# A xLSTM layer and a routed attention layer in one kernel: new order of the prologue, experts chosen by a sort, the last projection in pieces

## The diff under test

It does three things. The prologue is put in another order: the gate matmuls, exponentials and tanh of sequence 1 are issued while VectorE works on the recurrence of sequence 0, the scans and reciprocals of sequence 1 are spread over the steps of sequence 0's router, and the first query and key projection goes to a score bank (`ps_s[0]`), so that it can be issued ahead of the masks. The choice of experts uses VectorE's `max` (the eight largest of a row, sorted) and `max_index` (their places) for each of the two token tiles, and compares the first two places with the experts' numbers, instead of two rounds of maximum, comparison and exclusion; one step of the gates falls away. The projection of the last sequence is issued in pieces between the last transposes and values; the other sequences keep theirs.

```diff
@@ -16,9 +17,8 @@
 SCALE = float(DH) ** -0.5
-BELOW = -3.0e38
 NSMALL = 11
-TOP_STEPS = 16
+TOP_STEPS = 7
 LAST = B * PAIRS - 1
...
@@ -204,7 +204,7 @@
             for e in range(NE):
-                pool.memset(rev[:, e:e + 1], float(NE - e)).then_inc(s["consts"], 1)
+                pool.memset(expert[:, e:e + 1], e).then_inc(s["consts"], 1)
             pool.memset(goh[:, :], 0.0).then_inc(s["consts"], 1)
@@ -268,13 +268,14 @@
             input_times_z(0)
+            pool.wait_ge(s["c_ready"], 1)
+            input_times_z(1)
             rsqrt(rms, ms, "ms_ready", "rms_ready", 0)
             rsqrt(rs2, ve2, "ve2_ready", "rs2_ready", 0)
             rsqrt(rs3, ve3, "ve3_ready", "rs3_ready", 0)
             pool.wait_ge(s["w_small"], 16 * NSMALL)
             pool.wait_ge(s["xhT_ready"], 1)
             tokens_in(0)
-            input_times_z(1)
             rsqrt(rs1, ve1, "ve1_ready", "rs1_ready", 2)
@@ -408,19 +409,26 @@
             output_z(0)
+            normed_t(1)
+
+            act.wait_ge(s["sf_ready"], 4)
+            forget_input(1)
+            act.wait_ge(s["n_ready"], 1)
+            act.wait_ge(s["ez_ready"], 1)
+            input_exp(1)
+            act.wait_ge(s["dn_ready"], 1)
+            output_z(1)
             hidden_tokens(0)
-            normed_t(1)
-            forget_input(1)
-            input_exp(1)
-            routed_t(0)
-            output_z(1)
             act.wait_ge(s["w_small"], 16 * NSMALL)
             act.mul(k_b[:, :], k_b[:, :], SCALE).then_inc(s["kb_ready"], 1)
+            routed_t(0)
             router_hidden_t(0)
             gate_exp(0)
+            act.wait_ge(s["kb_ready"], 1)
+            act.wait_ge(s["qk_ps"], 1)
+            act.activation(k_m[0][:, :], ps_s[0][:, T:2 * T], ACT.Identity, bias=k_b[:, 0:1],
+                           scale=SCALE).then_inc(s["k_ready"], 1)
             choices_t(0)
-            act.wait_ge(s["kb_ready"], 1)
-            k_evac(0, 0)
             hidden_tokens(1)
@@ -473,13 +481,16 @@
+            def forget_chunk(q, k):
+                dve.reciprocal(s_f[:, k * 64:(k + 1) * 64], e_f[:, k * 64:(k + 1) * 64]).then_inc(s["sf_ready"], 1)
+
             def forget_chunks(q, first):
                 if first == 0:
                     dve.wait_ge(s["th_ready"], q + 1)
                     dve.tensor_scalar(e_f[:, :], e_f[:, :], 1.0, None, ALU.add).then_inc(s["sfa_ready"], 1)
                     dve.wait_ge(s["sfa_ready"], q + 1)
                 for k in range(first, first + 2):
-                    dve.reciprocal(s_f[:, k * 64:(k + 1) * 64], e_f[:, k * 64:(k + 1) * 64]).then_inc(s["sf_ready"], 1)
+                    forget_chunk(q, k)
@@ -570,31 +581,36 @@
-            def choose(rank, q):
-                if rank == 0:
-                    dve.wait_ge(s["lg_ready"], q + 1)
-                lg3, eq3 = tile2(lg[:, :]), tile2(eq[:, :])
-                o = tile2(goh[:, :])[:, :, rank * NE:(rank + 1) * NE]
-                steps[0] = 6 * rank
-                top = best[:, 2 * rank:2 * rank + 2]
-                step(dve.tensor_reduce(top, lg3, AX.X, ALU.max), q)
-                step(dve.tensor_tensor(eq3, lg3, bc(top, NE), ALU.is_equal), q)
-                step(dve.tensor_tensor(eq3, eq3, over_tiles(rev[:, :]), ALU.mult), q)
-                step(dve.tensor_reduce(hit[:, :], eq3, AX.X, ALU.max), q)
-                step(dve.tensor_tensor(o, eq3, bc(hit[:, :], NE), ALU.is_equal), q)
-                if rank == 0:
-                    step(dve.scalar_tensor_tensor(lg3, o, BELOW, lg3, ALU.mult, ALU.add), q)
-                else:
-                    dve.tensor_tensor(diff[:, :], best[:, 2:4], best[:, 0:2], ALU.subtract).then_inc(s["diff_ready"], 1)
+            def choose(q):
+                dve.wait_ge(s["lg_ready"], q + 1)
+                dve.memset(fence[:, :], 0.0)
+                for j in range(2):
+                    dve.max(top[:, j * NE:(j + 1) * NE], lg[:, j * NE:(j + 1) * NE]).then_inc(s["top"], 1)
+                steps[0] = 2
+                dve.wait_ge(s["top"], TOP_STEPS * q + 2)
+                dve.memset(fence[:, :], 0.0)
+
+                for j in range(2):
+                    dve.max_index(place[:, j * NE:(j + 1) * NE], top[:, j * NE:(j + 1) * NE],
+                                  lg[:, j * NE:(j + 1) * NE]).then_inc(s["place"], 1)
+                best = tile2(top[:, :])
+                dve.tensor_tensor(diff[:, :], best[:, :, 1], best[:, :, 0], ALU.subtract).then_inc(s["diff_ready"], 1)
+                dve.wait_ge(s["place"], 2 * q + 2)
+                for r in range(2):
+                    ids = expert[:, :].rearrange("p (o e) -> p o e", o=1).to_broadcast([128, 2, NE])
+                    here = tile2(place[:, :])[:, :, r:r + 1].to_broadcast([128, 2, NE])
+                    dve.tensor_tensor(tile2(goh[:, :])[:, :, r * NE:(r + 1) * NE], ids, here,
+                                      ALU.is_equal).then_inc(s["onehot"], 1)
             def gates(q):
-                steps[0] = 11
+
+                steps[0] = 2
                 g = [gate[:, bass.ds(4 * q + 2 * r, 2)] for r in range(2)]
                 dve.wait_ge(s["ediff_ready"], q + 1)
                 step(dve.tensor_scalar(gsum[:, :], ediff[:, :], 1.0, None, ALU.add), q)
-                step(dve.reciprocal(gsum[:, :], gsum[:, :]), q)
-                dve.tensor_scalar(g[0], gsum[:, :], 1.0, None, ALU.mult)
-                step(dve.tensor_tensor(g[1], ediff[:, :], gsum[:, :], ALU.mult), q)
+                step(dve.reciprocal(g[0], gsum[:, :]), q)
+                step(dve.tensor_tensor(g[1], ediff[:, :], g[0], ALU.mult), q)
+                dve.wait_ge(s["onehot"], 2 * q + 2)
                 for r in range(2):
@@ -607,11 +623,11 @@
-            def q_evac(n, p, b):
+            def q_evac(n, p, b, bank=ps_m):
                 if p == 0:
                     dve.wait_ge(s["mask_ready"], b + 1)
                 dve.wait_ge(s["qk_ps"], n + 1)
-                qp = ps_m[:, 0:T].rearrange("p (o t) -> p o t", o=1).to_broadcast([128, 2, T])
+                qp = bank[:, 0:T].rearrange("p (o t) -> p o t", o=1).to_broadcast([128, 2, T])
                 dve.scalar_tensor_tensor(tile2(q_m[p % 2][:, :]), qp, q_b[:, p:p + 1], tile2(seq(mask, b, 2 * T)),
@@ -682,8 +698,7 @@
                     logits(q2)
-                    choose(0, q2)
-                    choose(1, q2)
+                    choose(q2)
                 if q2 is not None and p == 5:
@@ -725,32 +740,35 @@
             hidden(0)
+
+            forget_chunks(1, 0)
             dve.wait_ge(s["w_small"], 16 * NSMALL)
             mean_square(0)
+            forget_chunk(1, 2)
             residual(0)
             moments_mid(0)
+            forget_chunk(1, 3)
             normed_mid(0)
-            forget_chunks(1, 0)
+            scans(1)
+            stabilized(1)
             router_hidden(0)
             router_moments(0)
             router_weighted(0)
-            forget_chunks(1, 2)
+            denominators(1)
             router_normed(0)
-            scans(1)
+            denominator_chunk(1, 0)
+            denominator_chunk(1, 1)
             logits(0)
-            choose(0, 0)
-            choose(1, 0)
-            stabilized(1)
-            denominators(1)
+            choose(0)
+            denominator_chunk(1, 2)
             gates(0)
-            for k in range(4):
-                denominator_chunk(1, k)
+            denominator_chunk(1, 3)
+            scan_c(1)
             masks(0)
+            q_evac(0, 0, 0, ps_s[0])
+            hidden(1)
             dve.wait_ge(s["w_in"], 16 * 5)
-            q_evac(0, 0, 0)
             v_evac(0, 0)
-            scan_c(1)
-            hidden(1)
             dve.wait_ge(s["x_in"], 16 * 2)
...
@@ -880,20 +898,28 @@
-            def project(b):
+            def project_gates(b):
                 pe.wait_ge(s["gcur_ready"], b + 1)
                 for half in range(2):
                     pe.matmul(ps_m[:, half * 128:(half + 1) * 128], g_cur[:, half * 128:(half + 1) * 128], ob_w[:, :],
                               start=(half == 0), stop=False, skip_group_check=True)
-                for p in range(PAIRS):
-                    if p == 0 or p == PAIRS - 1:
-                        pe.wait_ge(s["osum_ready"], PAIRS * b + (PAIRS if p else PAIRS - 1))
+
+            def project_pairs(b, pairs):
+
+                pe.wait_ge(s["osum_ready"], PAIRS * b + pairs[-1] + 1)
+                for p in pairs:
                     for half in range(2):
                         last = pe.matmul(ps_m[:, half * 128:(half + 1) * 128],
                                          o_sum[:, p * T + half * 128:p * T + (half + 1) * 128],
                                          o_w[:, p * D:(p + 1) * D], start=False,
                                          stop=(p == PAIRS - 1), skip_group_check=True)
-                last.then_inc(s["out_ps"], 1)
+                if pairs[-1] == PAIRS - 1:
+                    last.then_inc(s["out_ps"], 1)
+
```

(49 more changed lines are left out.)

## The computation

```python
# layer 1, on layernorm(x)
i_pre, f_pre, o_pre, z = split(x @ W + b, 4)
i_gate = 10 * tanh((i_pre + input_bias) / 10);  f_gate = -softplus(f_pre)
def step(c, n, m):                       # over 256 tokens, one by one
    m_next = maximum(f_t + m, i_t)
    i_s = exp(i_t - m_next);  f_s = exp(f_t + m - m_next)
    c = f_s * c + i_s * tanh(z_t)
    n = f_s * n + i_s
    h = sigmoid(o_t) * (c / (n + 1e-6))
x = x + h / rms(h) * scale
# layer 2, on layernorm(x)
h = relu(layernorm(x @ rW1.T + rb1) * ln_g + ln_b)
probs = softmax(h @ rW2.T + rb2)
tp, ti = top_k(probs, 2);  gates = one_hot(ti) * (tp / tp.sum())
for each expert e:                       # 16 heads of 8 features
    q, k, v = x @ qW[e].T + qb[e], x @ kW[e].T + kb[e], x @ vW[e].T + vb[e]
    out += gates[e] * (softmax(q k.T / sqrt(8)) v @ oW[e].T + ob[e])
x = x + out
```

## Where the time went without the edit

| | before |
|---|---|
| median of 3 executions | 1110.98 us |
| profiled execution | 1110.22 us |
| span of the profile | 1108.4 us |
| TensorE matmul busy | 1061.9 us, 96% |
| TensorE weight load busy | 818.3 us, 74% |
| ScalarE busy | 855.2 us, 77% |
| VectorE busy | 838.1 us, 76% |
| GpSimd busy | 676.3 us, 61% |

### Its profile

How to read it: one execution, slowest core, us unless ns; L and a number is a source line. 1 busy time by engine, 2 the same in 40 slices (tenths; PEclk the granted TensorE clock), 3 DMA queues, 4 the chain that set the end, 5 groups by cost and what they waited for, 6 DMA issues and landing times.

```text
span 1108.4 us, 25850 instructions
## 1 busy us (share of the span) xinstructions
PE 1061.9 (96%) x8144; PEld 818.3 (74%) x8144; DVE 838.1 (76%) x1988; ACT 855.2 (77%) x2949; POOL 676.3 (61%) x768
## 2 busy tenths in 40 slices
PE   3599999999999999999999999999999999999997
PEld 2377877778777787877778777777777778777775
DVE  5788787786877778687786877778687777867652
ACT  2298878787887878779687887878788687877874
POOL 1157666575666747666575756657667574765655
PEclk9999999999999999999999999999999999999999
DMA  5000000000000000000000000000000000000000
GB/s 188 1 1 2 2 5 1 5 0 5 0 0 5 0 5 0 2 3 0 5 0 5 0 0 5 0 5 0 5 0 0 5 1 6 1 3 5 2 6 6
DMA packets 9477, 7.78 MB, mean 7 GB/s; under 512 B 1880, under 2 KB 8160, under 8 KB 9440
## 3 DMA queue, kind: packets, MB, share of 16 engines
q1 hardware_dynamic: 9008, 7.04, 1.9%
q10 hardware_dynamic: 432, 0.26, 0.1%
HBM read 5.20 MB, written 2.10 MB: 7 GB/s over the span
## 4 chain that ended last, share of the span: by engine, by line
PE 71%; DVE 10%; ACT 7%; issue 6%; POOL 5%; DMA 0%; DVEq 0%; ACTq 0%; POOLq 0%
PE ps_v L877 17%; PE ps_t L865 17%; PE ps_s L853 16%; PE ps_m L892 5%; POOL prob L229 5%; ACT prob L364 4%; PE ps_m L836 4%; DVE negmax L626 3%; PE ps_v L842 3%; PE ps_m L837 3%; DVE q_m L615 1%; PE ps_v L783 1%; ACT probT L370 1%; PE ps_v L812 1%; ACT sq L331 1%
## 5 line engine op out<-in xcount | busy, mean ns | idle before, releaser
L229 POOL TENSOR_TENSOR prob<-prob,fac 128x512 f32<-128x512 f32 x512 | 516.1, 1039 | 307.3 <-DVE fac L638 307.2
L364 ACT ACTIVATE prob<-ps_s,negmax 128x256 f32<-128x256 f32 x1024 | 472.4, 495 | 87.9 <-DVE negmax L626 87.9
L626 DVE TENSOR_REDUCE negmax<-ps_s 128x4 f32<-128x1024 f32 x256 | 304.0, 1218 | 36.0 <-PE ps_s L853 36.0
L370 ACT ACTIVATE probT<-ps_t 128x512 f32<-128x512 f32 x512 | 285.2, 629 | 16.9 <-PE ps_t L865 13.3
L865 PE MATMUL ps_t<-ident,prob 128*128 128x128 f32 x2048 | 280.4, 277 | 10.0 <-ACT probT L370 5.7
L865 PEld LDWEIGHTS ps_t<-ident,prob 128*128 128x128 f32 x2048 | 226.8, 141 | 48.2 <-POOL prob L229 12.3
L853 PE MATMUL ps_s<-k_m,q_m 64*128 64x256 f32 x2048 | 258.0, 391 | 3.6 <-ACT prob L364 3.6
L877 PE MATMUL ps_v<-probT,v_m 128*64 128x256 f32 x2048 | 249.3, 385 | 0.8 <-DVE o_m L644 0.8
L853 PEld LDWEIGHTS ps_s<-k_m,q_m 64*128 64x128 f32 x2048 | 188.1, 187 | 70.9 <-ACT prob L364 35.1
L364 ACT ACTIVATION_READ_ACCUMULATOR prob<-ps_s,negmax 128x1 f32 x1024 | 233.7, 228 | 0.0
L877 PEld LDWEIGHTS ps_v<-probT,v_m 128*64 128x64 f32 x2048 | 135.7, 136 | 79.4 <-issue 20.3
(11 more groups left out here) (102 smaller groups left out, 873.3 us busy)
## 6 DMA issues: line engine op xcount, KB each, us to landing
out<-xs SPq DMA_DIRECT2D x16, 128.0 KB, 1.8
xs<-in_x SPq DMA_DIRECT2D x1, 768.0 KB, 10.6
q_w<-in_qW SPq DMA_DIRECT2D x1, 512.0 KB, 5.8
k_w<-in_kW SPq DMA_DIRECT2D x1, 512.0 KB, 6.7
v_w<-in_vW SPq DMA_DIRECT2D x1, 512.0 KB, 7.5
v_b<-in_vb SPq DMA_DIRECT2D x1, 512.0 KB, 7.9
o_w<-in_oW SPq DMA_DIRECT2D x1, 512.0 KB, 9.2
w_gates<-in_W ACTq DMA_DIRECT2D x1, 256.0 KB, 2.9
```

The lines of the kernel that those rows point to most:

```text
L229: pool.tensor_tensor(pr, pr, bc(fac[:, u * 4 + 2 * h:u * 4 + 2 * h + 2], T), ALU.mult).then_inc(s["scaled_ready"], 1)
L364: act.activation(prob[u][:, c * T:(c + 1) * T], ps_s[r][:, c * T:(c + 1) * T], ACT.Exp, bias=negmax[:, u * 4 + c:u * 4 + c + 1], accum_out ...
L370: act.activation(probT[2 * (p % 2) + r][:, h * 512:(h + 1) * 512], ps_t[h][:, :], ACT.Copy).then_inc(s["pT_ready"], 1)
L626: dve.tensor_reduce(negmax[:, u * 4:u * 4 + 4], ps_s[r][:, :].rearrange("p (c k) -> p c k", c=4), AX.X, ALU.max, negate=True).then_inc(s[" ...
```

## A guess before measuring

TensorE, busy 96% from first score to last pair, was taken to set the pace. Gains of 5.4 us (prologue), 9.5 us (loop) and 1.7 us (end), 16.6 us off 1111, gave 1094.5 us, between 1087 and 1104.

## On the chip

Run time went down by 1.3%.

| | before | after |
|---|---|---|
| median | 1110.76 us (4 executions) | 1096.88 us (4 executions, 1096.04 to 1097.66) |
| ratio to before | | 0.9868 (95% interval 0.9846 to 0.9889) |
| span of the profile | 1108.4 us | 1095.7 us |
| TensorE matmul busy | 1061.9 us | 1058.7 us |
| VectorE busy | 838.1 us | 815.3 us |

The two spans can be cut at the same instructions.

The account below looks back on a forecast made before the run.

Parts of the forecast that it names:

- the two smaller terms: The gains forecast at both ends of the kernel: 5.4 us ahead of the first score, 1.7 us after the last values.
- The loop: In 15 later sequences, a choice shorter by over 1 us clears most of TensorE's 12.3 us idle behind GpSimd's scaling: 9.5 us.
- The choice: Choice of experts on VectorE: twelve steps of about 0.2 us fall to about 1.1 us, 1.2 us less in the prologue.
- the case against: In the choice, each sort or index search takes about 1 us, making it 2 us longer: about 1130 us; slower 0.03.
- The prologue: Ahead of the first score, serial work moved into waits and a shorter choice save 5.4 us, with something given back.
- The 4.1 us: Prologue gain from the choice, the denominators, the projection and the last scan, before a little is given back.
- the 1.7 us: Prologue gain from moving the second sequence's output and z matmuls off the chain into waits: about 1.7 us.
- The end: After the last values, 4.2 us of projection shrink to about 2.1 us; less 0.4 us given back, 1.7 us gained.
- only one pair (0.4 us) lands earlier on the chain: At the kernel's end, of the projection moved ahead of the last values, one pair delays the chain, by 0.4 us.

## Review

### Why the prediction was right, and where it was off

The main cause of the 1.3% is the new choice of experts in the loop, as forecast. It comes between the logits and the softmax factors of the previous pair; with the sort the factors start 1.07 us behind the start of the logits instead of 2.60 us, GpSimd's scaling starts that much earlier, and TensorE's transposes no longer wait for it. With the new choice alone in the old kernel the time was 1098.96 us against 1111.33 us, and the loop (from the scores of the third cycle to the last scores) became 10.17 us shorter, all that the whole change takes from it. That it is the place and not the amount of VectorE's work was shown by an added maximum of 1.21 us in each sequence of the new kernel: ahead of the factors it cost 4.2 us (1101.07 us), in VectorE's idle time nothing that shows (1096.89 against 1096.88 us).

The measured 1096.88 us lies in the forecast range, 1087 to 1104 us. That does not test the two smaller terms: the loop's gain alone would have given about 1100.6 us, which lies in it too, and both of them missed.

**The loop, forecast 9.5 us, measured 10.2.** Mechanism and size were right. By the rows, it is 15 sequences times 0.68 us: the factors come 1.53 us earlier, and about 0.85 us of that is slack which TensorE does not feel (in the new kernel, 1.14 us of lateness by the added maximum cost 0.26 us a sequence, which leaves 0.88 us of slack). The forecast went by the idle time of the weight loads behind GpSimd, 12.3 us, and took most of it; that idle time fell to nothing, and the loop gained 2 us less than that.

**The choice, estimated at 1.1 us, measured 0.85.** It was 2.39 us before. `MAX8` takes 0.15 to 0.17 us and `FIND_INDEX8` 0.16 us, so the case against, with 1 us each and 1130 us in all, did not come.

**The prologue, forecast 5.4 us, measured 2.65.** The forecast added up 1.7 us for the output and z matmuls of sequence 1, moved into a wait, and 4.1 us for the choice, the denominators, the projection and the last scan, less a little given back. The 4.1 us came: from the logits' matmul to the first scores it takes 8.10 us (32.57 to 40.67 us) instead of 12.36 us (32.45 to 44.81 us). The step that failed was the 1.7 us: up to the logits' matmul nothing was gained (32.57 against 32.45 us). The moved matmuls became the chain themselves. A pair takes 2.09 us there, and two pairs with ScalarE's steps between them do not fit under the recurrence of sequence 0: its hidden state is ready at 18.62 us but is transposed at 20.54 us, where it was transposed at 18.89 us before. This delay of 1.65 us eats up what their old place sets free. The term was taken from the rows of the old chain, about 0.85 us a pair; what the pairs would hold up in their new place was not added up. With added matmuls in TensorE's waits, nothing else changed, a pair took 1.10 us, the hidden state was transposed at 18.18 us, the first scores came at 36.26 us, and the time was 1094.39 us.

Behind the first scores another 1.5 us of the prologue's gain was lost, and this the forecast did not have: a group of scores took 2.08 us where it took 1.13 us before, with a granted clock of 0.66 in that stretch, while the profile before lists 1.00 there. It need not come with the new order: two other runs with the same prologue list 1.00 in that stretch. From the first matmul to the scores of the third cycle they take 48.9 and 49.0 us, the profiled execution after 50.5 us, and the kernel before 53.0 us. So where the clock does not fall there, the prologue gains about 4.1 us. This also fits the difference between the profiles (12.7 us) and the medians (13.9 us): of the four executions after, two have a mean clock of 0.998 and spans of 1095.7 and 1095.9 us, two have 0.999 and 1.000 and spans of 1094.5 and 1094.2 us, and the one that was profiled is among the first two.

**The end, forecast 1.7 us, measured 0.15 us the other way.** That about 2.1 us of projection go from behind the last values was nearly right: from the start of the last values to the last addition it takes 4.29 us instead of 6.21 us. The step that failed was that only one pair (0.4 us) lands earlier on the chain. The first piece (gates and four pairs) delays the transposes behind it by 1.56 us, since TensorE was idle there for only 0.71 us, and the next ones add 0.47 us; the last values come 2.03 us later, counted from the last scores. With the projection in one piece again, the stretch from the last scores to the end took 26.33 us, against 26.51 us with the pieces.

The sum by the profiles is 2.65 + 10.20 - 0.15 = 12.7 us, and 16.6 were forecast.

### What to carry to other kernels

A short serial piece on an engine with 24% idle time can still set the pace, where another engine's work is released behind it: measure how late the release comes and how much slack there is, because here only the lateness beyond the slack was gained back. Before work is moved into a wait, add up what the wait holds at the speed of that stretch, which need not be the loop's; here a pair of matmuls took 2.09 us in a prologue that uses TensorE little, and 1.10 us where added matmuls kept it busy. And which operations run beside each other matters as much as their order: here a reordering that looked free cost 35 us, because it put one engine's small steps beside another's long ones.

### What the runs showed of the hardware

- VectorE can be held up by GpSimd. With the softmax factors put ahead of the old choice, VectorE's steps of 16 elements with two inputs in SBUF took 0.66 to 0.96 us instead of 0.17 us while GpSimd multiplied 128x512 tiles, and one-input maxima stayed at 0.17 us; GpSimd's multiplications kept their 1.04 us, and the kernel took 1146.56 instead of 1111.33 us. The Trainium skill, GPSIMD Engine Reference, section 8 (Key points), says that GpSimd shares its SBUF interfaces with VectorE and contends with VectorE instructions that have two SBUF inputs; the trace agrees, by 0.96 against 0.17 us, and a step could take nearly as long as one of GpSimd's multiplications (1.04 us).
- TensorE's clock. In the prologue a pair of gate matmuls took 2.09 us, with lines of 1.22 and 1.06 us that overlap a little, though the windows list a granted clock of 1.00 there. With the added matmuls it took 1.10 us in the same place. Later in that run a pair took 1.22 and 1.06 us again, at 50.51 us, where the windows list 0.50, that is 1.2 GHz; the clock had fallen after 4 us (40 to 44 us) in which TensorE was busy for 0.98 us. By these durations the prologue ran at the lower level while the windows listed 1.00. The Trainium skill, TensorE: Matmul & The Clock Gate, Part 1, has the array at 1.2 GHz by default and at 2.4 GHz once it is kept busy; the trace agrees by the 0.50 and by the durations, which for the prologue tell more than the listed clock.
- The same prologue does not always meet the same clock. After the change the windows list 0.66 at 48 to 52 us, and a group of scores took 2.08 us; in both runs with the added maximum, whose prologue is that of the kernel after, they list 1.00 there, and that group took 1.13 and 1.14 us. Counted from the first matmul, the scores of the third cycle then came 1.5 to 1.6 us earlier. What decides between the two was not found.
